# Attention output summed over eight pairs in a bank of its own by fp32r products, score blocks of two heads in one bank, value sums in mid-slot, scaling in halves

## The edit

The output of the eight pairs of a sequence is summed in one bank (`summed`, the channels in its rows) by three fp32r products a pair, and copied, turned back and added to x once for each sequence. For this the value sums and the output weights are split in a high and a low part. The short score blocks of both heads (256 columns) share the bank `z`, which frees a bank; the score blocks are computed in another order, where the two heads take unequal blocks side by side. `sum_values` and `output` move to the middle of TensorE's list, the value sums write to `ys[1]`, ScalarE copies the fourth turned bank in place of VectorE, and the scaling is done in halves, each with its own reciprocal. Two more slots come ahead of the loop, and the last slots are shifted by as much.

```diff
 SHIFTS = ((0, 3), (1, 3), (0, 2), (0, 0), (1, 2), (1, 0), (0, 1), (1, 1))
 
+SCORES = ((0, 0, 0), (1, 2, 0), (0, 0, 1), (0, 0, 2), (1, 2, 1), (0, 1, 0), (0, 1, 1), (1, 2, 2), (0, 1, 2), (1, 0, 0),
+          (0, 2, 0), (1, 0, 1), (1, 0, 2), (1, 1, 0), (0, 2, 1), (1, 1, 1), (0, 2, 2), (1, 1, 2))
+FIRST_IN_Z = SCORES.index((0, 1, 0))
...
-    xs, ys, zs = bank[0:2], bank[2:4], bank[4:6]
+    xs, ys, z, summed = bank[0:2], bank[2:4], bank[4], bank[5]
     turn0, turn1 = bank[6:8]
     slopes = [float(s) for s in alibi_slopes()]
     turn_to = (turn0, turn1, turn0, ys[0], turn1)
 
     def score_at(u, i):
-        return {3: xs[u][:, 0:512], 2: ys[u][:, 0:384], 0: ys[u][:, 384:512], 1: zs[u][:, 0:256]}[i]
+        return {3: xs[u][:, 0:512], 2: ys[u][:, 0:384], 0: ys[u][:, 384:512], 1: z[:, 256 * u:256 * u + 256]}[i]
...
-        wo = sb("wo", [P, PAIRS, D])
+        wo = core.early[:, 0].rearrange("p a c -> p (a c)")
+        wo_hi, wo_lo = sb("wo_hi", [P, PAIRS, D], F32R), sb("wo_lo", [P, PAIRS, D], F32R)
...
-        av_t = sb("av_t", [P, T])
+        av_hi, av_lo = sb("av_hi", [P, T], F32R), sb("av_lo", [P, T], F32R)
+        out_t = sb("out_t", [P, T])
...
-                for k in range(3, PAIRS + 3):
+                for k in range(5, PAIRS + 5):
                     slot(b, k, "STVPAO")
-            for k in range(3, PAIRS + 3):
+            for k in range(5, PAIRS + 5):
                 slot(B - 1, k, ("S" if k < 8 else "") + ("T" if k < 9 else "") + ("V" if k < 6 else "")
-                     + ("P" if k < 7 else "") + ("A" if k < 10 else "") + "O")
+                     + ("P" if k < 7 else "") + ("A" if k < 10 else "") + ("O" if k < 11 else ""))
...
+                pool.wait_ge(s_woh, 1)
+                nc.gpsimd.tensor_tensor(wo_lo[:].rearrange("p n c -> p (n c)"), wo,
+                                        wo_hi[:].rearrange("p n c -> p (n c)").bitcast(F32),
+                                        ALU.subtract).then_inc(s_wol, 1)
...
                 def scores(b, k):
                     n, ring = PAIRS * b + k, k % 2
+
+                    def product(u, i, part):
+                        rows, tile, keys = slice(DH * u, DH * u + DH), slice(P * i, P * i + P), slice(0, P * (i + 1))
+                        q_part, k_part = ((0, 0), (1, 0), (0, 1))[part]
+                        return pe.matmul(score_at(u, i), q_pair[rows, ring, q_part, tile],
+                                         k_pair[rows, ring, k_part, keys], start=part == 0, stop=part == 2)
+
                     pe.wait_ge(s_ql, n + 1)
                     pe.wait_ge(s_kl, n + 1)
-                    for i in (0, 3, 2, 1):
+                    for part in range(3):
                         for u in range(2):
-
-                            if i == 0 and u == 0 and past(n - 1):
-                                pe.wait_ge(s_ta, 3 * n - 3)
-                            if i == 0 and u == 1 and past(n - 3):
-                                pe.wait_ge(s_x, n - 3)
-                            if i == 1 and u == 0 and past(n - 2):
-                                pe.wait_ge(s_ac, n - 2)
-                            if i == 1 and u == 1:
-                                pe.wait_ge(s_vc, min(n + 2, N_PAIRS) if isinstance(n, int) else n + 2)
-                            rows = slice(DH * u, DH * u + DH)
-                            pe.matmul(score_at(u, i), q_pair[rows, ring, 0, P * i:P * i + P],
-                                      k_pair[rows, ring, 0, 0:P * (i + 1)], start=True, stop=False)
-                        for u in range(2):
-                            rows = slice(DH * u, DH * u + DH)
-                            pe.matmul(score_at(u, i), q_pair[rows, ring, 1, P * i:P * i + P],
-                                      k_pair[rows, ring, 0, 0:P * (i + 1)], start=False, stop=False)
-                        for u in range(2):
-                            rows = slice(DH * u, DH * u + DH)
-                            ins = pe.matmul(score_at(u, i), q_pair[rows, ring, 0, P * i:P * i + P],
-                                            k_pair[rows, ring, 1, 0:P * (i + 1)], start=False, stop=True)
-                            if i != 0:
+                            ins = product(u, 3, part)
+                            if part == 2:
                                 ins.then_inc(s_s, 1)
+
+                    if past(n - 1):
+                        pe.wait_ge(s_ta, 4 * n - 5)
+                    if past(n - 2):
+                        pe.wait_ge(s_ah, n - 2)
+                        pe.wait_ge(s_al, n - 2)
+                    for at, (u, i, part) in enumerate(SCORES):
+
+                        if at == FIRST_IN_Z:
+                            pe.wait_ge(s_vc, min(n + 2, N_PAIRS) if isinstance(n, int) else n + 2)
+                        if (u, i, part) == (1, 1, 0):
+                            pe.wait_ge(s_z, n + 1)
+                        ins = product(u, i, part)
+                        if (u, i, part) == (0, 1, 2):
+                            ins.then_inc(s_z, 1)
+                        if at >= len(SCORES) - 2:
+                            ins.then_inc(s_s, 1)
 
                 def turn(b, k, c):
                     n, ring = PAIRS * b + k, k % 2
                     if c == 0:
-                        pe.wait_ge(s_n, n + 1)
-
-                    if c == 0 and past(n):
-                        pe.wait_ge(s_td, 2 * n - 1)
+                        pe.wait_ge(s_n, 2 * n + 2)
+
+                        if past(n):
+                            pe.wait_ge(s_td, n)
+                        if k == PAIRS + 3:
...
                 def sum_values(b, k):
                     n, p, ring = PAIRS * b + k, k % PAIRS, k % 2
-                    pe.wait_ge(s_td, 2 * n + 2)
-                    pe.wait_ge(s_ta, 3 * n + 3)
+                    pe.wait_ge(s_td, n + 1)
+                    pe.wait_ge(s_ta, 4 * n + 4)
                     pe.wait_ge(s_vc, 8 * b + k // 4 * 4 + 4)
                     if not isinstance(n, int) or n + 2 < N_PAIRS:
 
-                        pe.wait_ge(s_sh, 8 * (n + 2) + 7)
+                        pe.wait_ge(s_sh, 8 * (n + 2) + 6)
...
                             col = P * (p % 4) + DH * u
-                            ins = pe.matmul(zs[0][DH * u:DH * u + DH, P * j:T], v[:, p // 4, j, col:col + DH],
+                            ins = pe.matmul(ys[1][DH * u:DH * u + DH, P * j:T], v[:, p // 4, j, col:col + DH],
                                             pt[:, ring, at:at + T - P * j], start=j == 0, stop=j == TT - 1)
                     ins.then_inc(s_a, 1)
 
                 def output(b, k):
                     n, p = PAIRS * b + k, k % PAIRS
-                    pe.wait_ge(s_ac, n + 1)
-                    if not isinstance(n, int) or n + 3 < N_PAIRS:
-
-                        pe.wait_ge(s_sh, 8 * (n + 3) + 6)
-                    else:
-                        pe.wait_ge(s_x, n)
-                    for i in range(TT):
-                        ins = pe.matmul(ys[1][:, P * i:P * i + P], av_t[:, P * i:P * i + P], wo[:, p],
-                                        start=True, stop=True)
-                    ins.then_inc(s_o, 1)
+                    pe.wait_ge(s_ah, n + 1)
+                    pe.wait_ge(s_al, n + 1)
+                    if p == 0 and past(n):
+
+                        pe.wait_ge(s_oc, seq(b, k))
+                    pe.matmul(summed[:], wo_hi[:, p], av_hi[:], start=p == 0, stop=False)
+                    pe.matmul(summed[:], wo_lo[:, p], av_hi[:], start=False, stop=False)
+                    pe.matmul(summed[:], wo_hi[:, p], av_lo[:], start=False, stop=p == PAIRS - 1).then_inc(s_o, 1)
+
+                def turn_out(b):
+
+                    pe.wait_ge(s_oc, b + 1)
+                    pe.wait_ge(s_td, PAIRS * (b + 1) if isinstance(b, int) else PAIRS * b + PAIRS + 3)
+                    for t in range(TT):
+                        ins = pe.transpose(turn0[:, P * t:P * t + P], out_t[:, P * t:P * t + P], ident[:])
+                    ins.then_inc(s_back, 1)
...
                         turn(b, k - 1, 2)
                     if "P" in work:
                         project(b, k + 1, 1)
+                    if "O" in work:
+                        output(b, k - 3)
+                    if "A" in work:
+                        sum_values(b, k - 2)
                     if "T" in work:
                         turn(b, k - 1, 3)
                     if "V" in work:
                         values(b, k)
                     if "T" in work:
                         turn(b, k - 1, 4)
-                    if "O" in work:
-                        output(b, k - 3)
-                    if "A" in work:
-                        sum_values(b, k - 2)
+                    if k == PAIRS + 3:
...
+                def av_high(b, k):
                     act.wait_ge(s_a, PAIRS * b + k + 1)
-                    nc.scalar.copy(av_t[:], zs[0][:]).then_inc(s_ac, 1)
```

(142 more changed lines are left out.)

12 lines of the change are left out of this document (6 added, 6 removed).

## The computation

```python
x = x + 0.5 * _L0_ffn_ref(_layernorm(x), ...)
x = x + _L0_attn_ref(_layernorm(x), w_qkv, w_out, b_out)   # the first attention
x = x + 0.5 * _L0_ffn_ref(_layernorm(x), ...)
x = x + 0.5 * _L1_ffn_ref(_layernorm(x), ...)
x = x + _L1_attn_ref(_layernorm(x), ...)                   # the second attention
x = x + 0.5 * _L1_ffn_ref(_layernorm(x), ...)

def _L0_attn_ref(x, w_qkv, w_out, b_out):                  # 16 heads of 64
    q, k, v = split heads of x @ w_qkv;  q = q * SCALE
    sim = q @ k^T + slopes * rel;  sim = where(causal, mask_value, sim)
    out = softmax(sim) @ v
    return out @ w_out + b_out
```

## Where the time went without the edit

| | before |
|---|---|
| time, median of 3 runs | 2075.19 us |
| profiled execution, its time / its span | 2074.7 / 2072.9 us |
| TensorE, VectorE, ScalarE busy in the whole span | 91%, 84%, 70% |
| the same in a stretch of 100 us in the first attention (300 to 400 us) | 98.49, 91.33, 79.46 us |
| the same from 1840 to 1860 us, second attention | 20.00, 18.48, 16.32 us |
| from the first score product of one slot to that of the next (400.92, 410.70) | 9.78 us |
| VectorE: copy of a turned bank, mean | 684 ns |
| VectorE: addition of the output to x, mean | 688 ns |
| VectorE: low part of q, mean; idle before it in 30 slots | 692 ns; 21.7 us |
| VectorE: reciprocal of the sums, mean | 201 ns |
| ScalarE: copy of a turned bank, mean | 569 ns |
| granted TensorE clock from 300 to 400 us | 1.00 |

### One profiled run, no edit

The page is one execution under the profiler, slowest core; times in us unless marked ns, Lnnn a source line. Parts: engine busy times, 40 slices in busy tenths (PEclk is TensorE's granted clock), DMA queues, the critical chain, the costliest instruction groups (busy, mean ns, idle before and its releaser), DMA issues. The chain is left out here.

```text
span 2072.9 us, 44846 instructions
## 1 busy us (share of the span) xinstructions
PE 1894.8 (91%) x13339; PEld 1480.8 (71%) x13339; DVE 1743.4 (84%) x5153; ACT 1446.3 (70%) x3803; POOL 151.4 (7%) x132
## 2 busy tenths in 40 slices
PE   4989899999999999969997797999999999999599
PEld 3877777777777777748876475677777777777377
DVE  6877889999999999967774698989999998999587
ACT  3547377778777778745571686778777787787487
POOL 0012300000000000000030430000000000000043
PEclk9999999999999999989998799999999999999799
DMA  2002100000000000000021230000000000000032
GB/s 68 1 7 78 37 12 4 8 8 3 10 8 3 11 6 5 1 21 1 1 61 33 66 98 26 12 4 8 11 3 8 8 3 11 6 5 1 11 112 82
DMA packets 69109, 44.72 MB, mean 22 GB/s; under 512 B 9449, under 2 KB 61793, under 8 KB 68961
## 3 DMA queue, kind: packets, MB, share of 16 engines
q1 hardware_dynamic: 68960, 43.17, 7.3%
HBM read 32.58 MB, written 2.10 MB: 17 GB/s over the span
## 5 line engine op out<-in xcount | busy, mean ns | idle before, releaser
L452 ACT ACTIVATE a_prob<-a_prob,a_neg_max 128x512 f32<-128x512 f32 (+3 forms) x1024 | 571.6, 562 | 251.3 <-DVE a_neg_max L528 251.3
L528 DVE CUSTOM_DVE_ANT_0 a_prob<-bank,a_rel 128x512 f32<-128x512 f32 (+3 forms) x1024 | 430.5, 486 | 13.1 <-issue 12.2
L376 PE MATMUL bank<-ident,a_prob 128*128 128x128 f32 x2560 | 374.9, 277 | 18.9 <-DVE a_prob L557 8.0
L376 PEld LDWEIGHTS bank<-ident,a_prob 128*128 128x128 f32 x2560 | 290.7, 141 | 108.5 <-ACT a_pt L457 44.5
L557 DVE TENSOR_SCALAR a_prob<-a_prob,a_inv 128x512 f32<-128x512 f32 (+3 forms) x1024 | 314.8, 382 | 4.5
L393 PE MATMUL bank<-a_pt,a_v 128*64 128x512 f32 (+3 forms) x2048 | 303.9, 439 | 0.0
L393 PEld LDWEIGHTS bank<-a_pt,a_v 128*64 128x64 f32 x2048 | 135.9, 136 | 152.7 <-issue 119.1
L457 ACT COPY a_pt<-bank 128x512 f32<-128x512 f32 x384 | 218.3, 569 | 4.8 <-PE bank L376 4.8
L452 ACT ACTIVATION_READ_ACCUMULATOR a_prob<-a_prob,a_neg_max 128x1 f32 x1024 | 198.5, 194 | 0.0
L337 PE MATMUL bank<-a_k_pair,a_q_pair 64*128 64x128 f32 (+3 forms) x1024 | 181.2, 347 | 10.0 <-DVE a_k_pair L544 7.0
L535 DVE COPY a_pt<-bank 128x512 f32<-128x512 f32 x256 | 175.0, 684 | 6.2 <-PE bank L376 6.2
(11 more groups left out here) (287 smaller groups left out, 3706.3 us busy)
## 6 DMA issues: line engine op xcount, KB each, us to landing
t_w<-in_L_ffn_w SPq DMA_DIRECT2D x64, 256.0 KB, 3.9
early<-in_L_ffn_w SPq DMA_DIRECT2D x32, 256.0 KB, 2.9
a_xt_seq<-pair_hi SPq DMA_DIRECT2D x64, 64.0 KB, 1.8
a_xt_seq<-pair_lo SPq DMA_DIRECT2D x64, 64.0 KB, 1.9
x_tokens<-in_L_attn_x SPq DMA_DIRECT2D x4, 512.0 KB, 7.2
out<-x_tokens SPq DMA_DIRECT2D x8, 256.0 KB, 2.4
early<-in_L_attn_w_qkv SPq DMA_DIRECT2D x2, 512.0 KB, 4.5
a_wo<-in_L_attn_w_out SPq DMA_DIRECT2D x2, 512.0 KB, 4.5
```

Of the source, the lines that this page charges most:

```text
L376: ins = pe.transpose(turn_to[c][:, col:col + P], prob[:, ring, u, src:src + P], ident[:])
L452: nc.scalar.activation(tile, tile, ACT.Exp, bias=neg_max[:, ring, o:o + 1], scale=-1.0, accum_out=total[:, ring, o:o + 1]).then_inc(s_e, 1)
L528: nc.vector.tensor_tensor_reduce(out=prob[:, ring, u, at:at + size], in0=score_at(u, i), in1=rel[:, T - size:T], scale=-slope, scalar=-MAS ...
```

## Measured

The edit cost 0.94% of the run time.

The changed kernel takes 2094.34 us (median of 4 runs, 2092.46 to 2095.51) against 2074.76 us of the kernel before (4 runs): ratio 1.0094, 95% interval 1.0078 to 1.0109. It is 19.6 us slower.

A forecast was written before the change was run, and what follows sets the result against it. Two nearly slot-long chains, TensorE and VectorE with ScalarE, were taken to bound 128 slots of 9.78 us: 58 us saved, less 13 and 4, leaves about 42, so 2033 us (2008 to 2062, 8 times in 10; faster 0.87).

The forecast's parts named there:

- the longer of two chains counted apart: Attention slots: TensorE's list falls to about 9.3 us, the VectorE and ScalarE chain to about 9.1; 0.45 us less a slot.
- sentence on the other side: Unequal blocks don't stream side by side and middle scores wait for the low part: 0.5 us more a slot, about 2097 us.
- the scores would shrink by 0.1 to 0.2 us: TensorE, scores of 2.12 us a slot: pairing one head's short block with the other's long one gives back 0.1 to 0.2.
- the output products would save 0.3 us: TensorE, each slot: three fp32r products of 512 columns, 0.67 us, replace output products of 0.99 us, saving 0.3 us.
- the value sums in mid-slot: TensorE's list, each slot: the forecast gave no cost for moving the value sums there.
- the half scaling would shorten the chain of VectorE and ScalarE: Behind the last exponentials stand 1.1 us of scaling instead of 2.46, and 0.6 of low part; chain about 9.1 us.
- ScalarE's added copy: ScalarE, each slot: gains a turned copy of 0.57 us, which fits inside its wait.
- each finished sequence would cost 0.8 us more: Turning, adding and copying each finished sequence: about 0.8 us x 16 = 13 us more.
- 4 us for longer drains and the splitting of the weights: Two more drain slots in each attention stage, with splitting the output weights: about 4 us more.

## Looking back

### Why the prediction was wrong

The forecast was 2033 us, a gain of 42 us; the kernel became 19.6 us slower. A slot is the handling of one pair of heads, and a usual slot is one away from the change of sequence; it was to fall by 0.45 us and rose by 0.28, from 9.77 to 10.05 us. Step by step:

**That the slot would be the longer of two chains counted apart, TensorE's list at about 9.3 us and the chain of VectorE and ScalarE at 9.1 us: wrong, and this is the main cause of the slower time.** The change ties the three engines into one ring of waits of 10.05 us. The value sums moved to a bank that the middle score blocks need, so these wait for the low part of the value sums, which VectorE makes last in its list, at 403.36 us; the first turn starts only at 405.03 us; ScalarE idles 0.48 us for it and does the rest of its exponentials later; the second half of the scaling and the low part follow. The forecast had named the wait for the low part only in its sentence on the other side, and had not followed it through the other engines.

Four runs show the ring. With only VectorE's low part moved ahead of the second half of the scaling, the scores went from 2.49 to 2.26 us, the slot to 9.82 us and the time to 2081.47 us: so the ring costs 0.23 us of the 0.28 a slot. With two of three output products taken away from TensorE, 0.45 us a slot, the slot stayed at 10.05 us and the kernel took 2090.88 us, only 3.5 us less. With only ScalarE's first copy moved behind the second exponential, the slot was 9.91 us and the time 2084.67 us; and with that move the same two products, left out as well, gave 46.6 us (2038.08 us).

The ring does not explain the whole distance to the forecast. Without it the kernel still took 2081.47 us, because TensorE's list was 9.82 us and not 9.3. That is 0.5 of the 0.7 us a slot by which the forecast was off, and comes from the next two steps.

**That the scores would shrink by 0.1 to 0.2 us: wrong.** They grew from 2.12 to 2.49 us. Put in alone in the kernel before, the new order took 2.26 us for the scores, 9.87 us for the slot and 7.9 us more in all; so 0.14 us are the order and the shared bank, and the other 0.23 us is the ring. The blocks of unequal length do overlap, but the second head's block in the shared bank has to start after the first head's has ended. The Trainium skill, "TensorEngine Tiling (Array Packing)", section "Gotcha 1: PSUM Pressure", says that different row tiles can't access one bank at the same time. In this program the second block waits for the first by a semaphore, which keeps that rule, and no run here tried it without.

**That the output products would save 0.3 us: right in kind, too large.** 0.99 us became 0.78 us. The three products advance by 0.23 us each, and the value sums behind them start only 0.32 us after the last, where the kind of product changes. The forecast set 3 x 0.22 us against 0.99 us and left that step out, though the 0.99 us had held one.

**A term that the forecast put at nothing: the value sums in mid-slot.** Their move adds one more change between products that use the whole array and products that use half of it: the fourth turn behind them now takes 0.41 us to the next products instead of 0.35, and the last turn 0.52 to the scores instead of 0.43 to the output products. "TensorEngine Tiling (Array Packing)" of the Trainium skill says in "Key Properties" that changing the tiling mode drains TensorE; these longer steps agree. What one such change costs was not measured by itself. The run meant for it, with value sums and output products in mid-slot alone, took 2542.9 us for other reasons: TensorE stood 2.16 us a slot for the low part of k, which stood behind a late copy in VectorE's list, and then ran 3.4 us a slot at the lower clock.

So without the ring TensorE's list is 9.82 us. An estimate from these lengths agrees: the slot of 9.87 us less the 0.14 us of the scores puts the list of before at 9.73 us, and 9.73 + 0.14 - 0.21 + 0.06 + 0.09 = 9.81 us. The 0.21 us saved were used up by the scores and the changes of kind. The ring adds 0.23 us. Against the slot of before it is 0.28 us x 126 slots = 35 us.

**That the half scaling would shorten the chain of VectorE and ScalarE: right in its terms, and it did not count in the slot.** Behind the last exponential stand 1.14 us of scaling and 0.69 us of the low part, as forecast (1.1 and 0.6). VectorE idles 0.50 us for the last exponential and 0.34 us for the first scores in each slot. ScalarE's added copy went into its wait for the first shift, which fell from 1.67 to 1.13 us.

**That each finished sequence would cost 0.8 us more: wrong in sign.** Before, the passage between sequences cost about 2.2 us over two usual slots; now it costs about 1.05 us. Three rows of before, then one of after:

```profile
438.65 1.01 DVE L572 BATCH_NORM_STATS2 tile_stats<-x_tokens  x4 [0.15 <-DVE x_tokens L566]
...
443.82 0.69 DVE L528 CUSTOM_DVE_ANT_0 a_prob<-bank,a_rel 128x512 f32<-128x512 f32 x1 [0.97 <-issue]
...
444.56 0.72 ACT L452 ACTIVATE a_prob<-a_prob,a_neg_max 128x512 f32<-128x512 f32 x1 [3.85 <-DVE a_neg_max L528]
```

```profile
465.53 0.69 DVE L569 CUSTOM_DVE_ANT_0 a_prob<-bank,a_rel 128x512 f32<-128x512 f32 x1 [1.62 <-issue]
```

VectorE's row statistics (1.01 us) and its idle time where the loop jumps back (0.97 us) stood ahead of the first shift, and ScalarE waited there 3.85 us for it instead of 1.67. The changed kernel pays less, although VectorE idles 1.62 us at that place. This gave back about 18 us, and is why the loss is 19.6 and not some 38 us. That VectorE's slack in the changed slot is the reason is argued, not shown: whether it or the statistics' new place did more was not tested, and with the low part moved ahead the passage cost 1.0 us more again. The forecast's 4 us for longer drains and the splitting of the weights came out at about 3 us outside the slots.

The sentence on the other side gave 2097 us, with scores 0.5 us longer than forecast, and the time was 2094.34 us. Its size for the scores was right (2.49 us against the 1.92 to 2.02 forecast), and the wait for the low part was there. That the total comes so close is partly luck: unequal blocks do overlap, the other products lost some 0.2 us a slot more that it had not counted, and the passages between sequences gave about 31 us against the forecast (18 us less in place of 13 us more).

### What to carry to other kernels

When a result moves to another bank, ask which engine reads it last and where that read stands in the engine's list: that place decides when the next writer of the bank may start; here one swap in VectorE's list, with the same work, gave 12.9 us. When two engines are both nearly full, sum the chain across engines through every new wait before you count a saving on one of them; the test is cheap: take work away from the busy engine, and if the slot stays the same, something else sets it. That does not make the work free: here it counted again as soon as the ring was open. And look at usual slots and at passages between sequences apart, since here they moved in opposite ways. When a kernel with an added wait is much slower than the wait, look at the granted clock of the slots.

### What the runs showed of the hardware

TensorE was booked as busy for 99.44 of 100 us while it waited in each slot. With 0.45 us of products a slot left out the wait grew, 0.46 us of it showed as idle time, and TensorE was booked for 95.22 us. So a wait of about 0.2 us is covered by the modelled tails and is seen only in the steps between starts and in the gaps between weight loads. Two rows show such a step in the changed kernel, from two narrow windows of TensorE's timeline: the last two long products start at 403.11, the first of the next six at 403.50 us, 0.39 us later, where 0.23 us is usual.

```profile
403.11 0.83 PE L343 MATMUL bank<-a_k_pair,a_q_pair 64*128 64x512 f32 x5
...
403.50 0.69 PE L343 MATMUL bank<-a_k_pair,a_q_pair 64*128 64x128 f32 x6
```

Where the loop over sequences jumps back, every eight slots in both kernels, VectorE idled 0.97 us in the kernel before and 1.62 us in the changed one, and the profile shows nothing that it waited for. That the jump is the cause is read from the place alone.

In the kernel before with only the value sums and output products in mid-slot, the granted clock was 0.51 from 408.2 to 411.6 us, after TensorE had stood 2.16 us, and about as long in nearly every slot; in the kernel before and in the changed one it was 1.00 from 300 to 400 us.
